# The last pair of tile 3 and the first down pairs take two other PSUM banks in turn, a round later each

### What is the reference?

```python
xn = layernorm(x)                                   # 2048 x 512
q, k, v = split(xn @ Wqkv + bqkv)                   # 128 columns each
s = softmax(q @ k.T / sqrt(128)) @ v @ Wo + bo
h = silu(xn @ Wg.T) * (xn @ Wu.T)                   # 1792 columns, int4 weights with
g = silu(h @ Wd.T)                                  # one scale per output and group of 128
return x + s * g
```

### What was edited?

Pair 15 is computed in round 5 of the loop and no longer in round 2, and goes to bank 7. Pairs 16 to 19 each follow one place later, on bank 5 (even) and bank 7 (odd) where they were on bank 7 (even) and bank 5 (odd). Pair 15 waits for pair 14; the first weighted-values product, which starts the sum in bank 6, waits for pair 13 where it waited for pair 15. Pair 20 and those after it, which are not early, come one place later among the last weighted products. ScalarE drains pairs 16 and 17 after the exponentials of rounds 6 and 7, and 18 and 19 after the loop; VectorE drains pair 15 ahead of its subtraction of round 5. The SiLU that writes into bank 5 waits for pair 18, and the transposes into bank 7 for pair 19.

```diff
@@ ffn_out
-                held = bank[7] if pair % 2 == 0 else bank[6] if pair < EARLY else bank[5]
+                held = (bank[7], bank[6])[pair % 2] if pair < EARLY - 1 else (bank[5], bank[7])[pair % 2]
@@ ScalarE: silu(1)
-                    act.wait_ge(*drained(early(AHEAD - 1)[1]))
+                    act.wait_ge(*drained(early(AHEAD - 2)[1]))
@@ ScalarE: the loop
-                if kp >= KP - 3:
-                    drain_early(EARLY + kp - (KP - 3))
+                if kp >= KP - 2:
+                    drain_early(EARLY + kp - (KP - 2))
...
+            drain_early(AHEAD - 2)
             drain_early(AHEAD - 1)
@@ VectorE: the loop
-                if kp < 3:
+                if kp < 2:
                     accumulate_early(13 + kp)
+                if kp == KP - 3:
+                    accumulate_early(EARLY - 1)
@@ TensorE: ffn_product
-                    elif pair == EARLY + 1:
+                    elif pair == EARLY - 1:
+                        wait_for_pair(EARLY - 2)
+                    elif pair == EARLY:
                         pe.wait_ge(s["max_reduced"], QT * NG)
                         pe.wait_ge(s["wo_fit_ready"], 1)
@@ TensorE: weighted_values, kp == 0
-                    wait_for_pair(EARLY - 1)
+                    wait_for_pair(EARLY - 3)
@@ TensorE: transpose_o
-                wait_for_pair(AHEAD - 2)
+                wait_for_pair(AHEAD - 1)
@@ TensorE: the loop
-                if kp < 3:
+                if kp < 2:
                     early_product(13 + kp)
                 if kp >= KP - 3:
-                    early_product(EARLY + kp - (KP - 3))
+                    early_product(EARLY - 1 + kp - (KP - 3))
@@ TensorE: the last weighted products
                 weighted_values(kp)
-                if kp == KP - PV_LAG:
-                    early_product(AHEAD - 1)
-                if kp < KP - 1:
+                if kp < KP - 2:
+                    early_product(AHEAD - 2 + kp - (KP - PV_LAG))
+                if KP - PV_LAG < kp < KP - 1:
                     ffn_product(FFN_ITEMS[made])
                     ffn_product(FFN_ITEMS[made + 1])
                     made += 2
```

### What does the profiler show before the change?

One profiled execution on the slowest core, in us unless ns is written; L12 is line 12 of the kernel. 1 busy time (PEld: TensorE's weight loads), 2 busy tenths in 40 slices (PEclk: granted clock), 3 DMA queues, 4 the chain that ended last, 5 costly groups with the idle time before them and its releaser, 6 DMA issues.

```text
span 117.5 us, 2750 instructions; the slowest of 8 cores (116.8 to 117.9 us)
## 1 busy us (share of the span) xinstructions
PE 96.8 (82%) x954; PEld 79.7 (68%) x954; DVE 88.6 (75%) x222; ACT 81.2 (69%) x168; POOL 69.9 (59%) x79
## 2 busy tenths in 40 slices
PE   6970886997899999999968799996999999986500
PEld 6960674886399599489846798984887777764300
DVE  0017999999898695589659844469889999899991
ACT  3001557686287487258999679998889898969740
POOL 7004589899829408034080002988189999999781
PEclk9999679999999999999999999999999999999996
DMA  2999999999999999998100000000000000000004
GB/s 43 194 269 286 302 360 204 211 241 211 176 170 160 178 168 187 181 171 152 37 0 0 6 0 0 0 0 8 0 0 0 6 3 0 0 0 0 3 24 155
DMA packets 6285, 12.05 MB, mean 103 GB/s; under 512 B 256, under 2 KB 2944, under 8 KB 6144
## 3 DMA queue, kind: packets, MB, share of 16 engines
q0 software_dynamic: 2224, 5.51, 29.3%
q1 hardware_dynamic: 3088, 5.24, 15.6%
q10 hardware_dynamic: 960, 1.14, 3.8%
HBM read 16.87 MB, written 0.52 MB: 148 GB/s over the span
## 4 chain that ended last, share of the span: by engine, by line
PE 36%; DVE 25%; ACT 16%; issue 10%; DMA 8%; POOL 2%; DVEq 0%; ACTq 0%; POOLq 0%
PE bank L1103 17%; DMA wqkv<-wqkv 8%; PE bank L1013 7%; DVE bn L695 5%; PE bank L1040 5%; ACT y_part L529 4%; PE bank L977 4%; DVE u L761 3%; DVE xnT L720 3%; ACT L544 2%; DVE ysum L761 2%; ACT p L607 2%; ACT bank L609 2%; DVE g L761 2%; DVE absmax L793 1%
## 5 line engine op out<-in xcount | busy, mean ns | idle before, releaser
L385 POOL TENSOR_TENSOR ysum<-ysum,y_part 128x1024 f32<-128x1024 f32 (+1 forms) x12 | 25.5, 2124 | 12.1 <-ACT y_part L529 11.1
L1103 PE MATMUL bank<-xnT,gate_up 128*128 128x256 f16 x224 | 30.7, 272 | 2.0 <-ACT y_part L529 0.7
L1103 PEld LDWEIGHTS bank<-xnT,gate_up 128*128 128x128 f16 x224 | 20.6, 97 | 7.1 <-DVE u L761 2.2
L761 DVE SCALAR_TENSOR_TENSOR g<-bank,gate_dq,g 128x256 f32<-128x256 f32 x37 | 17.7, 478 | 7.8 <-PE bank L1103 4.6
L529 ACT ACTIVATE y_part<-bank,down_dq 128x256 f32<-128x256 f32 x42 | 17.3, 492 | 2.1 <-PE bank L1103 2.1
L761 DVE SCALAR_TENSOR_TENSOR u<-bank,up_dq,u 128x256 f32<-128x256 f32 x37 | 17.5, 473 | 0.0
L1103 PE MATMUL bank<-h,down 128*128 128x256 f16 x112 | 16.0, 272 | 1.8 <-DVE ysum L761 0.7
L695 DVE BATCH_NORM_STATS2 bn<-x_rows 128x6 f32<-128x512 f32 x16 | 10.0, 676 | 8.3 <-DMA x_rows<-x 8.3
L1013 PE MATMUL bank<-xnT,wqkv 128*128 128x256 f16 (+1 forms) x72 | 12.7, 326 | 1.7 <-POOL wqkv L341 1.0
L1103 PEld LDWEIGHTS bank<-h,down 128*128 128x128 f16 x112 | 10.4, 97 | 4.8 <-DVE ysum L761 1.6
L977 PE MATMUL bank<-ident,x_rows 128*128 128x128 f32 x64 | 9.2, 286 | 5.4 <-POOL x_rows L326 4.7
(11 more groups left out here) (119 smaller groups left out, 179.4 us busy)
## 6 DMA issues: line engine op xcount, KB each, us to landing
x_rows<-x SPq DMA_DIRECT2D x3, 1024.0 KB, 18.0
gate_up<-gate_up_q POOLq DMA_DIRECT2D x1, 2560.0 KB, 31.4
down<-down_q POOLq DMA_DIRECT2D x1, 1792.0 KB, 33.0
x_rows<-x SPq DMA_DIRECT2D x2, 512.0 KB, 9.4
gate_up<-gate_up_q POOLq DMA_DIRECT2D x1, 1024.0 KB, 19.1
wqkv<-wqkv ACTq DMA_DIRECT2D x1, 768.0 KB, 10.0
x_res<-xT SPq DMA_DIRECT2D x1, 512.0 KB, 25.6
wo<-wo SPq DMA_DIRECT2D x1, 256.0 KB, 21.1
```

The costliest lines, as they stand in the source:

```text
L385: nc.gpsimd.tensor_tensor(ysum[:, js[0]:], ysum[:, js[0]:], y_part[:, tile % Y_RING, js[0]:], ALU.add).then_inc(s["y_added"], 1)
L761: nc.vector.scalar_tensor_tensor(dst, ffn_out(item), scale, dst, ALU.mult, ALU.add).then_inc(s["dve_drained"], 1)
L1103: last = nc.tensor.matmul(ffn_out(item), w, moving, start=(part == 0), stop=(part == 1))
```

### How long did it take before?

| what | value |
|---|---|
| time, median of 3 runs | 119.86 us (119.71 to 120.33) |
| the profiled execution's own time | 119.76 us |
| its span on the slowest core (core 2) | 117.9 us |
| spans of the 8 cores | 116.8 to 117.9 us |
| busy from 56 to 60 us: PE, DVE, ACT, POOL | 3.27, 2.78, 3.96, 0.47 us |
| busy from 60 to 66 us | 4.48, 4.57, 5.67, 2.06 us |
| busy from 77 to 81 us | 3.01, 2.91, 3.99, 3.47 us |
| busy from 90 to 100 us | 9.36, 9.29, 9.10, 9.86 us |
| busy from 100 to 110 us | 8.11, 9.40, 8.83, 9.54 us |

### What was predicted before the run?

TensorE's own work was taken to bound the loop from 66 to 77 us, GpSimd's sums the part behind; 1.08 + 0.2 - 0.4 = 0.9 us, cut to about 0.65, gave 119.2 us, range 118.6 to 120.0.

### Did it help?

New time over old: 0.990, so faster.

The changed kernel takes 118.80 us (median of 5 runs, 118.64 to 119.08), the kernel before 119.91 us beside it. The ratio is 0.990, with a 95% interval of 0.988 to 0.993: 1.1 us faster. The profiled execution's span is 117.0 us on its slowest core (117.9 before).

What follows compares the result with a forecast made beforehand.

Steps and rivals of the forecast that it cites:

- the cause: Attention loop: TensorE's 1.08 us wait before the first weighted product goes, with most of ScalarE's 0.88 and 0.76 us.
- a term of 0.2 us: Attention loop: an idle stretch before the first weighted product, counted as 0.2 us of gain at the loop's end.
- TensorE reaches the first weighted product near 64.1 us: Attention loop: with pair 15 three rounds later, that product, waiting only for pair 13, starts near 64.1, not 65.60 us.
- pair 19 waits about 0.4 us: Attention loop: pairs 17 and 19 share a bank, 17 drained after the last exponential; about 0.4 us of waiting for 19.
- the loop ends 0.6 to 0.9 us earlier: End of the attention loop: 1.08 + 0.2 - 0.4 = 0.9 us at most, so 0.6 to 0.9 us earlier.
- GpSimd's sums of the y parts cut the gain to about 0.65 us: Behind the loop: GpSimd's sums start near 73.2 us in either order, last until 78.44, and cut 0.9 to about 0.65.
- the gate: Behind the loop: GpSimd's y sums and tile 4 addition, leaving only 0.2 us to gain towards the next SiLU.
- TensorE, nearly full until 100 us, takes the gain over: Behind the sums: the gain of about 0.65 us is later taken over by TensorE, nearly full until 100 us.
- The rival: Loop's end: two late-drained down pairs hold TensorE up by more than 1.08 us, giving 120.2 us; chance of slower 0.10.

### Why was the prediction right, and what it had wrong?

The forecast was 119.2 us, between 118.6 and 120.0; the kernel takes 118.8 us, where it took 119.9. The gain is 1.1 us where 0.65 was forecast: the cause was named rightly, but the sum left out 0.43 us that a moved pair gave back and took a length on GpSimd for fixed. Both made it too small; a term of 0.2 us that was not gained set off a part of that.

The main cause is the one that was named: the first product of the attention weights with the values, which starts the sum in bank 6, had to wait until VectorE had drained the last pair of tile 3 from that bank. TensorE stood 1.08 us idle there, and the fifth and sixth exponential on ScalarE waited 0.88 and 0.76 us for that product and the next. With a wait of nearly the old length put back into the changed kernel, and nothing else, the time was 120.27 us, slower than before the change (ratio 1.0034, 1.0021 to 1.0048). With 0.60 us of the wait taken from the kernel before, by draining that pair one step sooner, banks and rounds untouched, the transposes of the attention output came 0.61 us earlier and the time was 119.20 us (ratio 0.9954, 0.9938 to 0.9970).

Step by step (times after the first exponential, where nothing else is said):

- That TensorE reaches the first weighted product near 64.1 us: right. It started at 3.08 us, which is 64.02 us in the clock of the trace before.
- That pair 19 waits about 0.4 us, since it shares a bank with pair 17, which ScalarE drains only after the last exponential: right, the row shows 0.39 us.
- That the loop ends 0.6 to 0.9 us earlier, by 1.08 us for the wait and 0.2 us for an idle stretch ahead of it, less 0.4 us: too small. The sum gives the product 1.28 us, while 64.1 us in place of 65.60 is 1.5 us. The idle stretch of 0.21 us is there after the change as well, so that term was nothing. What was left out is the pair that leaves the stretch ahead of the product: the small product there starts 0.43 us earlier (at 2.77 and not 3.20 us), the time of the pair's four products. With the 1.08 us and a remainder of 0.07 us this makes 1.58 us. Behind the first weighted product one pair enters and another leaves, which cancels out, so the last one should come 1.58 - 0.39 = 1.19 us earlier; the rows show 1.20.
- That GpSimd's sums of the y parts cut the gain to about 0.65 us: wrong, and this is the step that failed. What failed is the length of the sums, not the order of the work. GpSimd began them at the same place, as forecast (12.17 us before, 12.10 after), but took 4.86 us and not 5.33. The idle times of 0.33 and 0.20 us ahead of its next additions are gone; it works without a pause from the sums to the third operation behind them, and the SiLU of tiles 4 and 5, which waits for it, came 1.11 us earlier. With 0.47 us more for the sums the same rows give an estimate of 1.11 - 0.47 = 0.64 us, the forecast's 0.65. So by this estimate the gate stood where it was expected, and let the whole gain through only because the sums were shorter. That was not foreseen: I had taken a measured duration on one engine for a fixed one, though VectorE worked beside it.
- That TensorE, nearly full until 100 us, takes the gain over: it was carried through whole. From the transposes to the end of the span it is 37.1 us before and after.
- The rival, that the later down pairs hold up the last weighted products by more than the wait gave: its mechanism exists, its price doesn't reach. With the wait put back, the rest of the change cost some 0.44 us; with the down pairs in their old rounds and the wait gone, the stretch from the first exponential to the transposes was 0.41 us shorter than with the change, and the kernel took 118.67 us.

What the later rounds cost can be read on ScalarE, on which the transposes hang. The last exponential comes 1.89 us earlier, more than the first weighted product, since one pair less is drained among the exponentials (1.46 us with the wait gone and the old rounds). But behind it ScalarE now drains six down items (2.41 us) and not four (1.64 us), and 1.89 - 0.77 is the 1.12 us by which the transposes come earlier.

From the start of the first weighted product to the transposes it is 15.2 us in every kernel that has the down pairs in their old rounds and no new waits: 15.19 before, 15.18 with the last pair of tile 3 drained sooner, 15.18 with one pair moved past the last weighted product, and 15.24 with the wait gone and the down pairs in their old rounds. It is 15.65 us with the change and 15.63 with the change and the wait put back. So the gain of 1.1 us is 1.58 us of an earlier start, less some 0.44 us (0.41 to 0.46, by the comparison taken) for the later rounds of the down pairs. These rounds are no part of the gain, and the new banks don't ask for them: in the kernel of 118.67 us the banks are the new ones and the rounds the old ones, once VectorE drains the last pair of tile 3 and computes the fit of the output weights one subtraction sooner.

A product that could run did wait behind the one that couldn't: in the kernel before, the scores of round 5 needed only VectorE's first subtraction, over at 62.99 us, and started at 66.28 us, behind the weighted product. The Trainium skill, in "PSUM — Partial Sum Buffer", section "Engine vs sequencer instructions", says that matmuls start and complete in program order; by that rule one blocked product costs all behind it, and the trace agrees.

### What carries over to other kernels?

When a long sum takes over a PSUM bank, look at who held that bank last and when it is drained: the last small pair ahead of it can stop TensorE and everything that waits for the sum's first product. Move that pair to a bank that nobody needs soon, but look at each meeting that this makes in the other banks. Here, with the down pairs left in their old rounds, two such meetings (0.32 and 0.30 us of waiting) left the transposes only 0.60 us earlier; with both removed it was 1.53 us. Nor is an engine's measured time a fixed one for the forecast: here a sum on GpSimd became 0.47 us shorter without being touched. And compare traces from a common event in the kernel, not from the start of the span: 8 cores agreed to 0.1 us that way where their spans differed by 1.7 us.

### What did the runs show of the hardware?

In the traces a sum on GpSimd takes longer where VectorE runs the split of the output weights into high and low part beside it. In the view of one line, the two y sums of the kernel before and of the changed one:

```profile
L385 POOL TENSOR_TENSOR ysum<-ysum,y_part x2: 2353/2592/2830, 73.1 to 76.1; 128x1024 f32<-128x1024 f32 x2
```

```profile
L385 POOL TENSOR_TENSOR ysum<-ysum,y_part x2: 2355/2357/2359, 73.3 to 75.8; 128x1024 f32<-128x1024 f32 x2
```

Before, the split ran from 72.99 to 73.73 us, over the first 0.62 us of the first sum, and this sum took 2.83 us where the second took 2.35; after the change it ran from 71.18 us, ahead of the sums. In the two experiments with the down pairs in their old rounds, in that with pair 15 drained sooner and in that with one pair moved past the loop the split overlapped the sum again, and the longer of the two sums took 2.83 us in each; in the two with the wait put back it did not, and both took 2.35 or 2.36. No run moved the split alone, so that it is the cause is argued and not shown. The Trainium skill, "SBUF — State Buffer", section "SBUF: two separate sides", tells of a port pair that a VectorE operation with two SBUF inputs and a GpSimd operation that reads SBUF take in turn, each for the whole instruction. The split has both its inputs in SBUF and began first, so by that rule the sum stands still until it ends. The trace agrees in direction and not quite in size: the sum is 0.47 us longer, the overlap 0.62 us.

TensorE's clock fell during the longest stop. With the wait put back too long, TensorE stood still for 2.54 us. The granted clock was 1.00 in the first part of the stop (64.26 to 66.00 us) and 0.61 in the rest of it (66.00 to 66.80); in the 2.7 us behind that, with TensorE busy throughout, it was 0.50, which is 1.2 and not 2.4 GHz: the twelve products of the first weighted product took 1.46 us where they take 0.85. Behind stops of 1.08 us (the kernel before) and 1.37 us (the wait at its old length) the clock was 1.00. From 69.5 to 77 us it was 0.99 again. The stretch from the first exponential to the transposes was 2.51 us longer than with the shorter wait; 1.18 us of this is the later start, and the rest, 1.33 us, goes with the half clock. The Trainium skill, "TensorE: Matmul & The Clock Gate", section "What's actually happening", says that the throttled state is the default and activity releases it; the trace agrees: the clock fell while TensorE had no work and rose again while it worked.
